# A routed expert stage with layer 2 two tiles behind layer 1, deeper buffers, and a GpSimd clearing behind every write

## The edit

Layer 2 runs two tiles behind layer 1, so the order on TensorE is layer1(i), turn(i+2), layer2(i-2). Layer 1 of a tile fills one whole PSUM bank and signals once, at its end. There are three slots buffers, four gelu buffers, six weight blocks and 24 slot rows, and norming runs six tiles ahead. The slot rows lie in the space of `xs`, the gelu buffers in that of `adj_in`; `rrms_all` has space of its own. VectorE adds the bias first in each iteration and closes the row at its end; the last group's gate steps stand one to three iterations earlier. GpSimd clears a row of 320 floats on one partition behind every write. The semaphores of two input rings are shared by slot.

```diff
-RING = 16
-BLOCKS = 4
+RING = 24
+BLOCKS = 6
+PAUSE = 320
-    AHEAD = 4
+    AHEAD, LAG, TURNS, GELUS = 6, 2, 3, 4
...
-        slot_rows = sb("slot_rows", [P, RING, FWD])
+        slot_rows = xs[:].rearrange("p t d -> p (t d)")[:, 0:RING * FWD].rearrange("p (r w) -> p r w", r=RING)
+        pause_row = sb("pause_row", [1, PAUSE])
-        slot_t = sb("slot_t", [P, 2, SLOTS])
-        gelu_t = sb("gelu_t", [P, 2, C, SLOTS])
+        slot_t = sb("slot_t", [P, TURNS, SLOTS])
+        gelu_t = adj_in[:].rearrange("p r j n -> p (r j n)").rearrange("p (t c s) -> p t c s", t=GELUS, c=C)
-        rrms_all = slot_rows[:, 8:12, :].rearrange("p r w -> p (r w)")[:, 0:GROUP]
+        rrms_all = sb("rrms_all", [P, GROUP])
...
+            def pause(i):
+                after(pool, paused, i)
+                pool.memset(pause_row[:], 0.0).then_inc(paused, 1)
...
                 write_tile(i)
+                pause(i)
...
             def layer1(i):
                 pe.wait_ge(slots_copied, i + 1)
                 pe.wait_ge(block_ready, i + 1)
+                after(pe, gelu_ready, C * (i - FH_BANKS + 1))
                 for c in range(C):
-                    after(pe, gelu_ready, 2 * (2 * i + c // 2 - FH_BANKS + 1))
-                    mm = pe.matmul(bank((2 * i + c // 2) % FH_BANKS, c % 2 * SLOTS, SLOTS),
-                                   block_w[:, i % BLOCKS, c * P:(c + 1) * P], slot_t[:, i % 2, :],
+                    mm = pe.matmul(bank(i % FH_BANKS, c * SLOTS, SLOTS),
+                                   block_w[:, i % BLOCKS, c * P:(c + 1) * P], slot_t[:, i % TURNS, :],
                                    start=True, stop=True)
-                    if c % 2:
-                        mm.then_inc(fh_done, 1)
+                mm.then_inc(fh_done, 1)
...
-            layer1(0)
-            for i in range(1, NT):
+            for i in range(NT + LAG):
                 if i == LAST_RANKS:
                     prefix(G - 1)
-                if i + 1 < NT:
-                    turn(i + 1)
-                layer1(i)
-                layer2(i - 1)
-            layer2(NT - 1)
+                if i < NT:
+                    layer1(i)
+                if i + 2 < NT:
+                    turn(i + 2)
+                if i >= LAG:
+                    layer2(i - LAG)
...
             def gelu(i):
-                after(act, y_done, i - 1)
+                after(act, y_done, i - GELUS + 1)
+                act.wait_ge(fh_done, i + 1)
...
+            for i in range(4, AHEAD):
+                norm_slots(i)
+                copy_block(i - 1, expert_of(dve, i - 1))
+                if i == 4:
+                    stats2_of(G - 1)
+                    moments2_of(G - 1)
+            at = expert_of(dve, AHEAD - 1)
             for i in range(NT):
+                if i < TILES:
+                    add_bias(i, y_bias[:, i % 2, :])
+                else:
+                    add_bias(i, slot_rows[:, i % RING, X2:WID])
                 if i + AHEAD < NT:
                     norm_slots(i + AHEAD)
...
-                if i + 3 < NT:
-                    copy_block(i + 3, at)
+                if i + AHEAD - 1 < NT:
+                    copy_block(i + AHEAD - 1, at)
...
                 if i < TILES:
-                    finish(i)
-                else:
-                    take_second(i)
+                    close_first(i)
```

More of the change, by code:

```diff
@@ L203, in moe_gnn @@
         x_loaded = [sem(f"x_loaded{g}") for g in range(G)]
-        adj_loaded = [sem(f"adj_loaded{g}") for g in range(G)]
-        xt_loaded = [sem(f"xt_loaded{g}") for g in range(G)]
+        adj_loaded = [sem(f"adj_loaded{r}") for r in range(ADJ_RING)]
+        xt_loaded = [sem(f"xt_loaded{r}") for r in range(XT_RING)]
         w1_loaded = sem("w1_loaded")
@@ L271, in moe_gnn @@
         y_ready = sem("y_ready")
+        paused = sem("paused")
         added = [sem(f"added{r}") for r in range(RING)]
@@ L327, in load_adj @@
             def load_adj(g):
-                sp.dma_start(adj_in[:, g % ADJ_RING, :, :], adj_t[:, cols(g), :]).then_inc(adj_loaded[g], 16)
+                sp.dma_start(adj_in[:, g % ADJ_RING, :, :], adj_t[:, cols(g), :]).then_inc(adj_loaded[g % ADJ_RING], 16)
             def load_xt(g):
                 sp.dma_start(xs_t[:, g % XT_RING, :],
-                             x_t[:, g * GROUP:(g + 1) * GROUP]).then_inc(xt_loaded[g], 16)
+                             x_t[:, g * GROUP:(g + 1) * GROUP]).then_inc(xt_loaded[g % XT_RING], 16)
             load_x(0)
@@ L360, in spread @@
                 sp.wait_ge(rrms_stored, 16 * (g - SPREAD_FROM + 1))
-                sp.dma_start(rrms_all, rrms_rows[g % 2:g % 2 + 1, :].to_broadcast([P, GROUP])).then_inc(rrms_spread, 16)
+                sp.dma_start(rrms_all[:], rrms_rows[g % 2:g % 2 + 1, :].to_broadcast([P, GROUP])).then_inc(rrms_spread, 16)
             for g in range(XT_RING, G):
@@ L535, in _ @@
                     if s == G:
-                        pool.wait_ge(fh_done, 6)
+                        pool.wait_ge(fh_done, 3)
                     dispatch(s - 2, 0, 0)
@@ L539, in _ @@
                         pow_norms(s)
-                        pool.wait_ge(fh_done, 8)
+                        pool.wait_ge(fh_done, 4)
                     elif live(s + 2):
@@ L548, in _ @@
                     else:
-                        pool.wait_ge(fh_done, 10)
+                        pool.wait_ge(fh_done, 5)
                     dispatch(s - 2, 2, 0)
@@ L553, in _ @@
                     else:
-                        pool.wait_ge(fh_done, 2 if s < G else 12)
+                        pool.wait_ge(fh_done, 1 if s < G else 6)
                     dispatch(s - 2, 3, 0)
@@ L756, in layer2 @@
                 for c in range(C):
-                    mm = pe.matmul(bank(Y_BANK + i % 2, 0, P), gelu_t[:, i % 2, c, :],
+                    mm = pe.matmul(bank(Y_BANK + i % 2, 0, P), gelu_t[:, i % GELUS, c, :],
                                    experts[:, bass.ds(at + (OW2 + c * P), P)],
@@ L808, in bias_xt @@
             def bias_xt(g):
-                act.wait_ge(xt_loaded[g], 16)
+                act.wait_ge(xt_loaded[g % XT_RING], 16 * (g // XT_RING + 1))
                 act.activation(xs_t[:, g % XT_RING, :], xs_t[:, g % XT_RING, :], ACT.Identity,
@@ L871, in copy_slots @@
                 act.wait_ge(slots_turned, i + 1)
-                after(act, fh_done, 2 * (i - 1))
-                act.copy(slot_t[:, i % 2, :], ps[:, TURN_BANK + i % 2, 0:SLOTS]).then_inc(slots_copied, 1)
+                after(act, fh_done, i - TURNS + 1)
+                act.copy(slot_t[:, i % TURNS, :], ps[:, TURN_BANK + i % 2, 0:SLOTS]).then_inc(slots_copied, 1)
             def gelu(i):
-                after(act, y_done, i - 1)
+                after(act, y_done, i - GELUS + 1)
+                act.wait_ge(fh_done, i + 1)
                 for c in range(C):
-                    act.wait_ge(fh_done, 2 * i + c // 2 + 1)
-                    act.activation(gelu_t[:, i % 2, c, :],
-                                   ps[:, (2 * i + c // 2) % FH_BANKS, c % 2 * SLOTS:(c % 2 + 1) * SLOTS], ACT.Gelu,
+                    act.activation(gelu_t[:, i % GELUS, c, :],
+                                   ps[:, i % FH_BANKS, c * SLOTS:(c + 1) * SLOTS], ACT.Gelu,
                                    bias=block_w[:, i % BLOCKS, OB1 + c:OB1 + c + 1]).then_inc(gelu_ready, 1)
             copy_slots(0)
+            copy_slots(1)
             for i in range(NT):
@@ L886, in _ @@
                     tanh(G - 1)
-                if i + 1 < NT:
-                    copy_slots(i + 1)
+                if i + 2 < NT:
+                    copy_slots(i + 2)
                 gelu(i)
@@ L921, in place_adj @@
             def place_adj(g):
-                dve.wait_ge(adj_loaded[g], 16)
+                dve.wait_ge(adj_loaded[g % ADJ_RING], 16 * (g // ADJ_RING + 1))
                 after(dve, agg_done, g - 3)
@@ L954, in scale_agg @@
                                       agg[:, g % 3, :].rearrange("p (j q) -> p j q", j=JT),
-                                      rrms_all.rearrange("p (q j) -> p j q", j=JT),
+                                      rrms_all[:].rearrange("p (q j) -> p j q", j=JT),
                                       ALU.mult).then_inc(agg_r_ready, 1)
@@ L1229, in _, with add_bias, close_first @@
                     early_counts(1)
-            def finish(i):
-                r = i % RING
+            def add_bias(i, into):
                 dve.wait_ge(y_done, i + 1)
-                dve.tensor_tensor(y_bias[:, i % 2, :], ps[:, Y_BANK + i % 2, 0:P],
+                dve.tensor_tensor(into, ps[:, Y_BANK + i % 2, 0:P],
                                   block_w[:, i % BLOCKS, OB2:OB2 + P], ALU.add).then_inc(y_chain, 1)
+            def close_first(i):
                 dve.wait_ge(y_chain, i + 1)
-                row = slot_rows[:, r, :]
+                row = slot_rows[:, i % RING, :]
```

(45 more changed lines are left out.)

## The program it belongs to

```python
x = x + gnn(layernorm(x), adj)         # 128 graphs of 64 nodes
#   neighbor_sum = adjacency @ x;  h = silu(rmsnorm(agg @ W1 + b1) * w);  out = h @ W2 + b2
x = x + ffn(layernorm(x))
#   top_w, top_i = top_k(xf @ Wg + bg, 2);  top_w = softmax(top_w)
for e in range(E):                     # E = 8, D = 128, H = 512
    h = gelu(xf @ W1[e] + b1[e])       # exact gelu
    out = out + w_dense[:, e:e + 1] * (h @ W2[e] + b2[e])
```

## Where the time went without the edit

| | us |
|---|---|
| median of 3 runs (range) | 480.48 (478.89 to 480.77) |
| profiled execution, its time | 479.66 |
| profiled execution, its span | 477.8 |
| PE busy | 456.5 |
| DVE busy | 340.1 |
| ACT busy | 307.1 |
| POOL busy | 269.0 |

### Profiler output for the unedited kernel

How to read it: one execution, slowest core, us unless ns; L and a number is a source line. 1 busy time by engine, 2 the same in 40 slices (tenths; PEclk the granted TensorE clock), 3 DMA queues, 4 the chain that set the end, 5 groups by cost and what they waited for, 6 DMA issues and landing times.

```text
span 477.8 us, 13855 instructions
## 1 busy us (share of the span) xinstructions
PE 456.5 (96%) x3585; PEld 408.3 (85%) x3585; DVE 340.1 (71%) x1438; ACT 307.1 (64%) x942; POOL 269.0 (56%) x276
## 2 busy tenths in 40 slices
PE   8999998999999985999999999999999999999995
PEld 5677776677777764699999999999999999999995
DVE  6788787777787682678876776676577677667662
ACT  4566555555555642477777777777777777777773
POOL 3333676667666664457777555555357454554554
PEclk9999999999999998899999999999999999999998
DMA  6995334343333222225555554433156433343310
GB/s 200 378 317 158 84 82 94 86 97 87 89 83 79 52 69 76 62 57 148 138 139 151 137 141 125 114 99 96 30 146 171 127 110 104 106 112 98 88 34 13
DMA packets 50835, 54.61 MB, mean 114 GB/s; under 512 B 10249, under 2 KB 39474, under 8 KB 50760
## 3 DMA queue, kind: packets, MB, share of 16 engines
q1 hardware_dynamic: 42048, 35.14, 30.0%
q0 software_dynamic: 8240, 18.29, 11.0%
q10 hardware_dynamic: 472, 0.29, 0.2%
HBM read 33.56 MB, written 21.52 MB: 115 GB/s over the span
## 4 chain that ended last, share of the span: by engine, by line
PE 65%; DMA 16%; POOL 6%; issue 6%; DVE 5%; ACT 1%; POOLq 0%; SPq 0%; DVEq 0%
PE ps L757 27%; PE ps L742 26%; DMA slot_rows<-rrms_rows 10%; PE ps L648 5%; DMA rrms_rows<-powers 5%; PE ps L735 3%; POOL powers L476 3%; DVE agg_r L953 3%; POOL dispatched_rows L495 2%; PE ps L662 2%; POOL powers L484 1%; DMA xs<-in_x 1%; PE ps L612 1%; PE ps L622 1%; DVE sum_sq L940 0%
## 5 line engine op out<-in xcount | busy, mean ns | idle before, releaser
L879 ACT ACTIVATE gelu_t<-ps,block_w 128x128 f32<-128x128 f32 x568 | 162.1, 368 | 35.2 <-PE ps L742 34.5
L757 PE MATMUL ps<-experts,gelu_t 128*128 x1136 | 150.3, 275 | 0.4 <-ACT gelu_t L879 0.3
L742 PE MATMUL ps<-slot_t,block_w 128*128 128x128 f32 x1136 | 150.1, 275 | 0.5 <-ACT slot_t L873 0.5
L757 PEld LDWEIGHTS ps<-experts,gelu_t 128*128 128x128 f32 x1136 | 138.3, 192 | 0.7 <-issue 0.7
L742 PEld LDWEIGHTS ps<-slot_t,block_w 128*128 128x128 f32 x1136 | 138.1, 192 | 0.7 <-ACT slot_t L873 0.7
L495 POOL DMA_INDIRECT dispatched_rows<-payload,row_idx x80 | 79.2, 990 | 62.2 <-PE ps L648 32.3
L511 POOL DMA_INDIRECT out_y<-slot_rows x71 | 69.9, 984 | 64.6 <-DVE slot_rows L1252 50.6
L507 POOL DMA_INDIRECT forwarded_rows<-slot_rows x71 | 70.7, 996 | 47.4 <-DVE slot_rows L1238 36.0
L805 ACT ACTIVATE hidden<-ps,vec_cols 128x512 f32<-128x512 f32 x64 | 44.0, 687 | 54.0 <-PE ps L648 53.5
L648 PE MATMUL ps<-agg_r,w1b 128*128 128x512 f32 x128 | 62.0, 627 | 10.9 <-DVE agg_r L953 10.6
L1143 DVE COPY block_w<-experts 128x644 f32 x142 | 70.5, 497 | 1.2 <-issue 1.2
(11 more groups left out here) (152 smaller groups left out, 446.0 us busy)
## 6 DMA issues: line engine op xcount, KB each, us to landing
slot_rows<-forwarded_rows SPq DMA_DIRECT2D x63, 131.0 KB, 2.7
slot_rows<-dispatched_rows SPq DMA_DIRECT2D x79, 67.0 KB, 2.0
xs<-in_x SPq DMA_DIRECT2D x16, 256.0 KB, 6.8
xs_t<-in_x_t SPq DMA_DIRECT2D x16, 256.0 KB, 3.6
experts<-in_f_w SPq DMA_DIRECT2D x16, 256.0 KB, 4.8
slot_rows<-rrms_rows SPq DMA_DIRECT2D x13, 256.0 KB
adj_in<-in_adj_t SPq DMA_DIRECT2D x16, 128.0 KB, 5.0
dispatched_rows<-payload,row_idx POOLq DMA_INDIRECT x80, 3.8
```

The source lines that it names most:

```text
L742: mm = pe.matmul(bank((2 * i + c // 2) % FH_BANKS, c % 2 * SLOTS, SLOTS), block_w[:, i % BLOCKS, c * P:(c + 1) * P], slot_t[:, i % 2, :], ...
L757: mm = pe.matmul(bank(Y_BANK + i % 2, 0, P), gelu_t[:, i % 2, c, :], experts[:, bass.ds(at + (OW2 + c * P), P)], start=(c == 0), stop=(c = ...
L879: act.activation(gelu_t[:, i % 2, c, :], ps[:, (2 * i + c // 2) % FH_BANKS, c % 2 * SLOTS:(c % 2 + 1) * SLOTS], ACT.Gelu, bias=block_w[:, ...
```

## Measured

Run time went up by 2.0%.

Over eight runs each on one chip, the changed kernel took 489.63 us (488.35 to 491.02) against 480.26 us (478.75 to 481.11), a ratio of 1.0202 (95% interval 1.018 to 1.0223). It is slower by about 9.4 us, and outside the forecast range.

What follows compares the result with a forecast made beforehand. TensorE's throughput was taken to bound the expert stage. From 480.5 us, minus 0.7 (gaps at the ends), minus 0.7 (GpSimd's end), plus 0.4 (VectorE's wait) gave 479.5 us, between 477.3 and 482.5.

Steps and rivals of the forecast that it cites:

- the term for GpSimd's end behind the last layer 2: At the stage's end: if GpSimd's 3.31 us stall doesn't recur, up to 1.5 us go; counted as 0.7 us gained.
- TensorE's rate bounds the stage, and the new lag can recover only gaps at the ends: Expert stage: 142 tiles at 1.90 us on TensorE stay; waits of 0.52 and 0.22 us go, together 0.7 us gained.
- VectorE, six tiles ahead, waits for the forwarded rows: At the first forwarded rows, VectorE waits for a landed write and a 2.7 us load; 0.4 us lost.
- The strongest way to slower: Clearing behind each GpSimd write: 0.70 us would make tiles 1.98 us, ending about 492 us; 0.3 to 0.6 us likelier.

## Afterwards

### Why the prediction was wrong

The forecast was 479.5 us against 480.5 us before, with 482.5 us as the upper bound; the kernel took 489.6 us, 1.020 times the time of before.

*The main cause.* GpSimd's closing drain grew from 3.9 us to 10.5 us. The drain is the last instruction on GpSimd, and the program ends with it. All data had landed by 477.1 us, and the program ended at 485.4 us; before, the two were 476.9 and 477.8 us. The drain became long because the deeper ring, through the constant RING, moved the last three dispatches of second-choice rows in GpSimd's order from tiles 16, 20 and 24 to tiles 24, 28 and 32. With those three alone put back in the changed kernel, the drain was 3.8 us and the ratio 1.011 instead of 1.020. With the ring of 24 (and so the moved dispatches) alone added to the kernel before, the drain was 10.3 us and the ratio 1.015, though TensorE had lost nothing in the middle of the stage. Clearings don't make it: without them the drain was 11.0 us and the ratio 1.019. Nor do 24 semaphores: with them alone 4.1 us and 1.001.

*The step that failed* is the term for GpSimd's end behind the last layer 2: "if the stall doesn't recur, up to 1.5 us more go", counted as 0.7 us gained. It measured 7.9 us lost. The stall was a wait of 3.31 us ahead of GpSimd's fifth write from the end in the kernel before, and the prediction took its absence for a gain. The stall indeed didn't recur, and that was the costly case: in every kernel traced, either one write near the end stalled and the drain took 3.2 to 4.1 us, or none of the last writes stalled and the drain took 10.3 to 11.0 us. Behind the last weight load of TensorE the changed kernel took 13.5 us and the kernel before 5.6 us. The drain stands in no group of the page and counts as no busy time, and the prediction had no term for it; the list of instructions at the program's exit has it. The Trainium skill says in "VectorE: DVE Perf Modes", section "The DRAIN you can't avoid", that the drains which the runtime puts before and behind a program take a constant of about 12 ns on all five engines. The drains here carry a line of the kernel itself, and only SyncE's is that short, at 7 ns: GpSimd's took 3,908 and 10,523 ns.

*TensorE's rate bounds the stage, and the new lag can recover only gaps at the ends:* right as to the ends. It counted 0.7 us. The first layer 2's wait of 0.52 us and the last one's of 0.22 us are both gone in the trace after; the 0.71 us that the first layer 1 waits stayed, as forecast. With 0.7 us gained there and 2.5 us lost in the middle (next step), the way from the first layer to the last took 1.8 us more, 272.1 us instead of 270.3.

*VectorE, six tiles ahead, waits for the forwarded rows:* the mechanism agrees with the trace, the size does not. The term was 0.4 us; VectorE's waits there went from 0.5 to 6.0 us, and TensorE's weight loads lack 2.5 us between 300 and 400 us. They lack 2.2 us without the clearings, and 1.4 us with the clearings alone in the kernel before, so both parts of the change bring such gaps there, and their losses don't simply add. Norming six tiles ahead and closing the rows later weren't run apart from each other.

*The strongest way to slower was the clearing,* at 0.70 us or more a tile. It took 0.43 us, inside the 0.3 to 0.6 us taken as likelier, and even in the stretch from 350 to 400 us GpSimd was busy for 42.8 of 50 us. It isn't free, however: alone in the kernel before it gave a ratio of 1.014 (1.010 to 1.018). In the changed kernel, taking it out changed the ratio from 1.020 to 1.019, within the intervals. Writes with a clearing behind them leave GpSimd 1.49 us apart at the end instead of 1.28 us. Why the clearing alone costs 1.4% in the kernel before, and why its runs spread over 5.6 us, isn't explained.

*What is left* when the dispatches are put back, 1.1% or about 5 us, agrees in kind with the two smaller losses: weight loads lack 2.3 us between 300 and 400 us in that kernel, and 8.4 us pass behind its last weight load instead of 5.6. That split was read from one trace and wasn't tested by a run.

*What stays open* is why the place of three dispatches decides. The traces agree with a rule of position, drawn from two places of the stall: the stalled write is that of tile 137 where the last dispatch stands at tile 24 (before, with a clearing, with 24 semaphores, with a ring of 16, with the dispatches put back), and that of tile 141 where it stands at tile 28 (ring of 20), 113 tiles behind it each time. With the last dispatch at tile 32, it would be tile 145, and there are only 142 tiles. A smaller stall did not move with the dispatches: 1.33 us of idle time ahead of the write of tile 124 in the kernel before, 1.51 us there with the ring of 24. The long drain ended about 9.1 us behind GpSimd's last work in all five kernels that have it, the short ones 1.7 to 2.4 us behind it. That would fit something that GpSimd has to do once and meets either between writes or in the drain; this is a guess, and what it would be, no run shows. Two traces speak against a load of instructions over the DMA queues: no packet of the queues for instructions moved during the stall in the kernel before (466.2 to 469.4 us) or behind GpSimd's last work in the changed kernel (476.1 to 485.4 us).

### What to carry to other kernels

Before a reordering is credited, look at what stands behind the last useful instruction: compare the time at which the last data land with the end of the span, and read the exit's drains engine by engine. A stall that vanishes from between two writes needn't be a gain: here it went together with a drain 6.6 us longer, where nothing overlaps it. And when a buffer's depth is also used to place other work in an engine's order, change the depth with that work pinned, or the run measures both.

### What the runs showed of the hardware

- GpSimd's drain at the program's end took either 3.2 to 4.1 us or 10.3 to 11.0 us, for the same 222 indirect DMAs, depending on where three of them stood over 100 tiles earlier. In the second case it ran on for 7.7 to 8.1 us after SyncE had seen the last write land (477.1 to 485.2 us in the changed kernel).
- The row of GpSimd's last write ends at 475.80 us, and SyncE's wait for its data passed at 477.1 us. The Trainium skill states in "Perfetto Trace Analysis", section "DMA Instruction — SWDGE (GPSIMD)", that such a row ends when the descriptors are written and not when the data have moved; the trace agrees.
- A clearing of 320 floats on one partition took 0.35 us in the quiet end of the stage, 0.43 us on average in the changed kernel and 0.53 us when added to the kernel before. Why it varies wasn't tried.
